# Input layout and issue order of the first loads in an eight-core graph-attention kernel

### Which function is being tuned?

```python
# network 0
nx = ln(x, ln1_g, ln1_b)
q, k, v = heads(nx @ wq + bq), heads(nx @ wk + bk), heads(nx @ wv + bv)   # 8 heads of 32
bias = where(adj > 0, 0.1 * adj * adj, -inf)
x1 = x + merge(softmax(q @ k.T / sqrt(32) + bias) @ v) @ wo + bo
x  = x1 + gelu(ln(x1, ln2_g, ln2_b) @ w1 + b1) @ w2 + b2
# network 1, two layers
for l in range(2):
    s = (x @ Wq[l].T + bq[l]) @ (x @ Wk[l].T + bk[l]).T / sqrt(128)
    a = where(adj == 0, 0, softmax(where(adj == 0, -1e10, s)))
    x = ln(x + (a @ x) @ Wc[l].T, ln_g[l], ln_b[l])
```

### What does the change do?

The host lays x out so that a chain's partition holds its two rows side by side, 2 KB, where they were two pieces of 1 KB in memory; and the adjacency so that a partition's eight tiles lie side by side, 2 KB, where they were eight pieces of 256 B. What arrives in SBUF is the same, byte for byte. The adjacency load is issued after that of chain 2 instead of ahead of it. No engine's order changes. ("The third chain" is chain 2.)

```diff
-    x_v = x.rearrange("(g t p) d -> g p t d", g=CHAINS, p=P)
-    adj_v = adj.rearrange("(t p) k -> p t k", p=P)
+    x_v = x.rearrange("(g p) (t d) -> g p t d", g=CHAINS, p=P, t=TILES)
...
             sp.dma_start(raw_a[:, qk:], wqkvo[:, qk:]).then_inc(vo_loaded, 16)
-            sp.dma_start(adj_in.rearrange("p g t k -> p (g t) k"), adj_v).then_inc(adj_loaded, 16)
             sp.dma_start(res[:, 2], x_v[2]).then_inc(x_loaded[2], 16)
+            sp.dma_start(adj_in.rearrange("p g t k -> p (g t k)"), adj).then_inc(adj_loaded, 16)
             sp.dma_start(res[:, 3], x_v[3]).then_inc(x_loaded[3], 16)
...
-    x_parts = np.split(x.reshape(-1, D), CORES)
-    adj_parts = np.split(adj.reshape(-1, NODES), CORES)
+    def by_partition(a, chains):
+
+        a = a.reshape(CORES, chains, -1, P, a.shape[-1]).transpose(0, 1, 3, 2, 4)
+        return np.ascontiguousarray(a.reshape(CORES, chains * P, -1))
+
+    x_parts, adj_parts = by_partition(x, CHAINS), by_partition(adj, 1)
```

More of the change, by code:

```diff
@@ L56, in gnn_kernel @@
 def gnn_kernel(nc, x, adj, columns, row_vectors, wqkvo, w1, w2, w_net1, out):
-    D = x.shape[1]
+    D = x.shape[1] // TILES
     DC = D // P
@@ L65, in gnn_kernel @@
     QUADS = P // HD
-    assert x.shape[0] == CHAINS * ROWS and D == 256 and HD == 32 and H * NODES == 512 and DC == TILES
+    assert x.shape[0] == CHAINS * P and D == 256 and HD == 32 and H * NODES == 512 and DC == TILES
     SCALE0 = float(HD) ** -0.5
     SCALE1 = float(FF) ** -0.5
-    x_v = x.rearrange("(g t p) d -> g p t d", g=CHAINS, p=P)
-    adj_v = adj.rearrange("(t p) k -> p t k", p=P)
+    x_v = x.rearrange("(g p) (t d) -> g p t d", g=CHAINS, p=P, t=TILES)
     out_v = out.rearrange("(g t p) d -> g p t d", g=CHAINS, p=P)
@@ L1415, in dram @@
         return nc.dram_tensor(name, shape, dt, kind=kind).ap()
-    gnn_kernel(nc, dram("x", [rows, 256]), dram("adj", [rows, NODES], I32),
+    gnn_kernel(nc, dram("x", [CHAINS * P, TILES * 256]), dram("adj", [P, CHAINS * TILES * NODES], I32),
                dram("columns", [P, sum(COLUMNS.values())]), dram("row_vectors", [1, len(ROW_VECTORS) * 256]),
```

### What does the profiler show before the change?

How to read it: one execution, slowest core, us unless ns; L and a number is a source line. 1 busy time by engine, 2 the same in 40 slices (tenths; PEclk the granted TensorE clock), 3 DMA queues, 4 the chain that set the end, 5 groups by cost and what they waited for, 6 DMA issues and landing times.

```text
span 171.9 us, 3309 instructions; the slowest of 8 cores (167.6 to 171.9 us)
## 1 busy us (share of the span) xinstructions
PE 142.9 (83%) x1212; PEld 130.7 (76%) x1212; DVE 106.2 (62%) x256; ACT 108.6 (63%) x251; POOL 89.3 (52%) x124
## 2 busy tenths in 40 slices
PE   6751199978999689899999999999999998999500
PEld 6730199756896469899999999999999987988300
DVE  4160755799999999635457051330175879875794
ACT  3155048978999559799373148998067858687400
POOL 8941198995988975935811802602002023219961
PEclk9998559999999999999999999999999999999985
DMA  5999270007000000000000000000000000000213
GB/s 135 206 249 286 92 255 4 2 0 248 4 0 0 4 0 0 4 0 0 4 0 0 4 0 0 0 6 0 0 6 0 0 0 4 0 0 0 65 61 122
DMA packets 4303, 7.56 MB, mean 44 GB/s; under 512 B 1472, under 2 KB 3520, under 8 KB 3904
## 3 DMA queue, kind: packets, MB, share of 16 engines
q1 hardware_dynamic: 4288, 7.35, 14.1%
HBM read 6.30 MB, written 1.05 MB: 43 GB/s over the span
## 4 chain that ended last, share of the span: by engine, by line
PE 53%; DVE 17%; DMA 9%; ACT 7%; POOL 6%; issue 5%; SPq 2%; DVEq 0%
PE bank L286 44%; DMA res<-x 9%; PE bank L294 3%; ACT le L742 3%; DVE scratch L1148 2%; DVE kT L1125 2%; PE bank L467 2%; POOL scratch L916 2%; DVE st L1089 2%; PE bank L449 2%; DVE scratch L1138 2%; DVE xT_lo L1109 1%; POOL rstd L908 1%; DVE res L1234 1%; ACT kT L661 1%
## 5 line engine op out<-in xcount | busy, mean ns | idle before, releaser
L904 POOL TENSOR_SCALAR rstd<-mv 128x2 f32<-128x2 f32 x16 | 5.1, 316 | 50.0 <-DVE mv L1098 49.6
L944 POOL TENSOR_TENSOR hT_lo<-scratch,hT_hi 128x512 fp32r<-128x512 f32 x8 | 10.3, 1292 | 21.9 <-ACT hT_hi L709 21.8
L286 PE MATMUL bank<-xT_hi,w_hi 128*128 128x256 f32 x64 | 18.9, 296 | 0.7 <-issue 0.5
L286 PE MATMUL bank<-w_hi,hT_hi 128*128 128x256 f32 x64 | 18.2, 284 | 0.0
L286 PE MATMUL bank<-w_lo,hT_hi 128*128 128x256 f32 x64 | 18.1, 283 | 0.0
L286 PE MATMUL bank<-w_hi,hT_lo 128*128 128x256 f32 x64 | 18.1, 283 | 0.0
L286 PE MATMUL bank<-xT_lo,w_hi 128*128 128x256 f32 x64 | 18.1, 283 | 0.0
L286 PE MATMUL bank<-xT_hi,w_lo 128*128 128x256 f32 x64 | 18.1, 283 | 0.0
L286 PE MATMUL bank<-xT_hi,w_qkvo_hi 128*128 128x256 f32 x32 | 10.6, 331 | 7.7 <-DVE xT_lo L1109 7.7
L703 ACT ACTIVATE scratch<-bank,cols 128x256 f32<-128x256 f32 x32 | 13.4, 469 | 2.9 <-PE bank L286 2.8
L1089 DVE BATCH_NORM_STATS2 st<-res 128x6 f32<-128x256 f32 x32 | 12.0, 416 | 5.1 <-DMA res<-x 4.9
(11 more groups left out here) (117 smaller groups left out, 502.6 us busy)
## 6 DMA issues: line engine op xcount, KB each, us to landing
res<-x SPq DMA_DIRECT2D x4, 256.0 KB, 10.5
raw_a<-w_qkvo SPq DMA_DIRECT2D x2, 512.0 KB, 7.2
raw_b<-w SPq DMA_DIRECT2D x1, 1024.0 KB, 15.6
raw_a<-w SPq DMA_DIRECT2D x1, 1024.0 KB, 4.9
raw_b<-w_net SPq DMA_DIRECT2D x1, 1024.0 KB, 4.8
out<-res SPq DMA_DIRECT2D x8, 128.0 KB, 1.8
rows<-row_vectors SPq DMA_DIRECT2D x1, 768.0 KB, 14.7
scratch<-adj SPq DMA_DIRECT2D x1, 256.0 KB, 14.9
```

The source lines that it names most:

```text
L286: last = mm(dst, lhs(t, a), rhs(t, b), start=(n == 0), stop=(n == len(parts) - 1))
L904: nc.gpsimd.tensor_scalar(rstd[:, g], mv[:, g, :, 1], EPS, None, ALU.add).then_inc(rstd_ready[g], 1)
L944: nc.gpsimd.tensor_tensor(h[1], hf[g][:, k % 2], h[0].bitcast(F32), ALU.subtract)\
```

### How fast was the old version?

| what | value |
|---|---|
| time, median of 2 runs | 173.58 us |
| the profiled execution: its time, its span on the slowest core | 173.68 us, 171.9 us |
| spans of the 8 cores | 167.6 to 171.9 us |
| PE, DVE, ACT, POOL busy | 83%, 62%, 63%, 52% of the span |
| DMA packets under 512 B, under 2 KB, all | 1472, 3520, 4303 |
| chain that ended last | PE 53%, DVE 17%, DMA 9% (all of it res<-x), ACT 7%, POOL 6% |

### What was expected?

The prediction took the kernel to be bound by its first loads where the change acts: 4.6 us of earlier start, plus about 1 for the clock, less about 0.6 lost, gave 5.0 us, or 168.6 us, range 165.5 to 172.0.

### Did it help?

Faster: a run takes 1.9% less time than it did.

The changed kernel takes 170.62 us (median of 11 runs, 169.24 to 171.49) against 173.96 us for the kernel before on the same chips: ratio 0.9812, with a 95% interval of 0.9764 to 0.9860. That is 3.3 us, or 1.9%: faster beyond doubt, by slightly under 2%, with the interval on both sides of 2%. The profiled execution has a span of 168.5 us on its slowest core, now core 5.

The account below looks back on a forecast made before the run.

Parts of the forecast that it names:

- The gate: Before chain 0's first q product: TensorE idle 6.60 us for VectorE's low part, whose first edge term waits 5.69 us for the adjacency.
- The low part: VectorE's low part of chain 0, 1.91 us after the adjacency's first term: start at about 15.4 us instead of 19.97.
- The w1 split of ScalarE: Ahead of chain 0's q eviction, waiting for w1 until 21.89 us: w1 expected near 17.5 us, some 4 us earlier.
- 0.6 us lost on the way: Between the early start and the kernel's end: about 0.6 us of the gain taken off the sum.
- The sum: Whole kernel: 4.6 us earlier start, plus about 1 for the clock, less about 0.6 lost, is 5.0 us.
- The clock term: TensorE's clock, half speed from about 17 to 26 us, may stay higher after a shorter gap: 1 to 2 us more.
- The reason given for the slow pieces: First loads, about 4 to 17 us: DMA engines nine tenths busy at 206 to 286 GB/s, small pieces costing engine time.
- The way to slower: Adjacency, issued behind chain 2, lands after 20 us; VectorE waits, all shifts 1.5 us to 175.1; slower by over 2%: 0.03.

### Why was the prediction right, and which of its steps missed?

The forecast was 168.6 us, 5.0 us faster, in a range of 165.5 to 172.0. The measured 170.62 us lies in the range and on the forecast side, 3.3 us faster, two thirds of what was forecast. The chance of 0.68 stood on faster by over 2%; the measured 1.9%, with its interval on both sides of 2%, leaves that open.

**Main cause.** The adjacency, 256 KB cut into 1,024 pieces of 256 B, landed late (9.3 to 14.9 us after its issue on the eight cores) and made chain 2's x, behind it, and w1 late. With the adjacency alone laid out in 2 KB pieces it landed after 8.7 to 9.6 us and w1 after 10.6 to 12.7 us instead of 9.7 to 15.6, chain 2's statistics began at 14.45 us at the latest instead of 18.71, and the kernel took 0.9822 of its time before (0.9759 to 0.9885); with the whole change 0.9812. The other two parts bring nothing by themselves: the adjacency issued behind chain 2 alone gave 1.0061, x alone in 2 KB pieces 1.0062. They were not run on top of the new adjacency, where 0.9812 against 0.9822 leaves them nothing that stands out of the noise.

**The gate was named rightly.** The prediction had TensorE idle behind VectorE's low part of chain 0, and VectorE behind the adjacency (the low part is that of chain 0's transposed activations, for which TensorE's first q product waits). On the slowest core VectorE's wait for the adjacency fell from 5.69 to 0.38 us. The low part was forecast for 15.4 us; it starts at 14.04 to 15.38 us on all eight cores. The w1 split of ScalarE was forecast near 17.5 us; it started at 17.38 us on the slowest core and by 18.46 us on six others.

**The step that missed: the gain of the slowest core was taken for the kernel's, with 0.6 us lost on the way.** The sum (4.6 us of earlier start, "an early shift should mostly reach the end") was read on one core, the one that ended last before and used the adjacency last (first edge term at 18.06 us, 12.89 to 15.61 us on the other seven). For that core it held, and more: its first q product came 5.45 us earlier and its span fell by 5.6 us, from 171.9 to 166.3 us. But the time is that of the last core, whichever it is. After the change another one ended last, at 168.5 us: its first q product started first of all, at 14.86 us, but 153.6 us passed from there to the end, 2.5 us more than the 151.1 us on the slowest core before. So the longest span fell by 3.4 us only. On the other seven cores the kernel takes 150.2 to 151.7 us behind the first q product, as before (149.7 to 151.4 us), so there the shift did reach the end; but the median start of that product moved by only 2.8 us, from 18.57 to 15.79 us. All this is read from one profiled execution of each kernel.

**Two waits set the late cores after the change, and the prediction had neither.** On the core with the latest first q product (17.60 us) the product waits 2.7 us beyond the ready low part for TensorE's transposes of chain 1, which stand ahead of it and wait for GpSimd's normalisation of chain 1. Chain 1's x came late to that core (its statistics begin at 10.02 us, 7.88 to 9.27 us on the other seven), and the normalisation took 2.47 us instead of 1.09 to 1.77, beside a VectorE that does not pause. This wait is not new: before the change it held the core that used the adjacency first, whose product started at 17.90 us with the low part ready at 15.17 us.

On the core that ended last a subtraction of VectorE took 3.82 us instead of 0.74 beside GpSimd's weight splits, and TensorE idled for 3.75 us meanwhile. The Trainium skill, "SBUF — State Buffer", section "Who interferes with whom", says that a VectorE instruction with two SBUF inputs contends with a GpSimd instruction that reads SBUF, that the port pair they share is an exclusive lock, and that the order of issue decides which one blocks. The trace agrees: GpSimd was at work when the subtraction began at 28.08 us, and the subtraction, some 0.7 us by itself, ended at 31.90 us, 0.5 us behind GpSimd's second split. What these two waits cost was not measured alone: with GpSimd's last two splits of w1 moved behind the step that waits for VectorE, the subtraction took 1.77 us at most, but the load of network 1's weights was issued at 36.0 to 39.0 us instead of 31.4 to 34.4 us, ScalarE waited 2.9 to 5.3 us for it, and the kernel took 172.71 us, more than with the change as it stands.

**The clock term.** Forecast 1 to 2 us, about 1 in the sum. On the slowest core of before, the 24 products of chain 0's q and k took 5.46 us before, all at half of full speed (1.2 GHz of 2.4), and 4.55 us after, when the clock was still at half as they began and rose before they ended. So 0.9 us on this pair, close to the sum. But it did not reach the end: from the first q product on, that core took 151.1 us before and 151.0 us after. And the core that ended last after the change lost the clock again behind its 3.75 us of idle time (granted 0.70 and 0.61 in the stretches 30 to 35 and 35 to 40 us), and its 24 products there took 5.46 us.

**The reason given for the slow pieces was not borne out.** The prediction took small pieces to cost the DMA engines time. The time of all packets did not fall: 14.1% of 171.9 us before is 24.2 us for each of 16 engines, 14.9% of 168.5 us after is 25.1 us. Nor did the engines move more in the time that they were busy: from 5 to 15 us, 245 to 313 GB/s at 0.90 to 1.02 busy on the eight cores before, 258 to 320 GB/s at 0.93 to 1.01 after. What differs is the stretch behind: from 15 to 20 us, with loads still outstanding, the engines were 0.51 to 0.76 busy on seven cores before (0.55 on the slowest) and 0.85 to 1.00 on seven after. The pieces make loads land late while the engines are not full, and the profile, which shows only the mean of the 16, does not tell by what. The time that SyncE takes to issue the loads does not explain it: with x alone in 2 KB pieces the issues were done at 6.9 us instead of 11.0 us on the slowest core, and the adjacency there, its own issue done by 3.5 us, was still not used before 18.70 us.

**Not slower, as forecast.** The way to slower was the adjacency landing after 20 us from its later place. In the changed kernel VectorE used it by 13.54 us on every core. With 256 B pieces in that place it was used at 16.3 to 17.6 us on seven cores, and the kernel was 0.6% slower, so the place alone was a small loss, which the new pieces took away.

### What carries over to other kernels?

Here a load of 256 KB in 1,024 pieces was dear for itself and for the loads issued behind it, and its layout gave all of the gain where the order of issue gave none. So lay small inputs out on the host so that a partition's part is one piece, before shuffling the order of issue. Moving the step that waits for such a load out of the way gains nothing if the next step waits for its neighbour: with VectorE's low part of chain 0 moved ahead of the wait, the first q product started as early as with the change (14.55 to 16.70 us) and the kernel took 0.9993 of its time before, since TensorE then stopped at the transposes of chain 2. When the time is that of the slowest of several cores, read the gate on all of them before summing: the slowest core's own gain is an upper bound, since another core may be the last after the change (here 5.6 us on that core, 3.4 us from the longest span to the longest).

### What did the runs show of the hardware?

- The landing of one and the same load differed by several microseconds between the cores: the adjacency in 256 B pieces took 9.3 to 14.9 us from issue to landing on the eight cores of one execution, and in 2 KB pieces, at the same place in the order of issue, 8.7 to 9.6 us.
- 1,024 pieces of 256 B held back the next load: with the adjacency in 2 KB pieces the statistics of chain 2, whose x is issued behind it, began at 12.84 to 14.45 us instead of 13.23 to 18.71 us. Taking 512 pieces out of x, with the adjacency left in 256 B pieces, gained nothing (1.0062). The Trainium skill, "DMA: Bandwidth & Descriptors", section "Specifications", gives 512 B as the smallest transfer at line rate. Pieces of 512 B gave 0.9897 (0.9810 to 0.9984), and 2 KB pieces 0.9822: the middle lies at somewhat over half the gain, which by that rule would be whole, but the interval does not decide it.
- A waiting engine can be a service to its neighbour. On the slowest core before, VectorE's 5.69 us of waiting was also the time in which GpSimd's normalisation of chain 1 ran undisturbed (1.09 us). On the two cores where it ran wholly beside a busy VectorE, one before and one after the change, it took 2.47 us.
